# A graph convolution's range sums: two tables with zeros behind each range, added by the node stage

## The chip, the core and the metric

The kernel runs on one core of a Trainium2 chip. The metric is the device time of one execution in microseconds; a time is the median of its runs. A core has TensorE (PE, with its weight loads, PEld), VectorE (DVE), ScalarE (ACT), GpSimd (POOL) and SyncE (SP), each with an instruction stream of its own, and sixteen DMA engines. The streams meet only at semaphores.

## The reference

Two layers of a graph network on 12,500 nodes of 256 features with 212,500 edges (100,000 pairs in both directions and a loop at each node), which are sorted by destination. Everything is float32. The first layer, cut to what matters here, is:

```python
src, dst = src[argsort(dst)], sorted(dst)
x_s, x_v = split(node_input)                 # 64 scalars, 64 vectors of 3
w = silu(edge_scalars @ fc_w1) @ fc_w2       # 4 x 64 weights of an edge
mid = products of w, edge_attr and lin1(x)[src]   # 8 x 64 values of an edge
agg = segment_sum(mid, dst, n)               # the sum over a node's edges
x1 = layernorm(lin2(agg) + self_connection(x) ...)
```

A second layer (attention over the same edges, then a layer norm) follows. The change lies in how `segment_sum` is stored and read again.

## The kernel before

`project_sources` (line 167) computes `y_rows`, the projected features that the edges gather, and a fit test over the edge lists by which `gnn` picks this way of working. Then `convolve_in_order` (line 749) runs the first layer, and `attend_in_order` the second.

The convolution takes the sorted edges in *tiles* of 128. Three tiles are a *range* (a "sub" in the code, `RUN = 3`), four ranges a *group* of 12 tiles, three groups a *turn* (`SUB_TURN`). There are 556 ranges, 139 groups and 47 turns. A range's edges fall on few nodes: its sums have 32 rows, starting at the range's first node.

Per tile POOL gathers 128 rows of 1 KB into `xg` (line 977); it may run ten tiles (`LEAD`) ahead of PE's sums, and waits for `agg_done`, which PE raises after every pair of tiles. Per pair DVE makes the products `mids` (lines 1347, 1352), and per tile the selection matrix `sel` (line 1332). PE adds a tile with four matmuls into one of two PSUM banks (`add_up`, line 1027, eight instructions with the weights' loads), the even ranges into one bank and the odd ones into the other, and after each pair computes the edge weights of a later pair (`weigh`, line 1007) and, twice per group, the hidden layer (`hidden`, line 994).

Neighbouring ranges can share rows: the last nodes of one are the first of the next. Before, a range's sums are complete only with what the range before left for those rows: `hand_on` (line 1044) adds the previous range's copied sums through `hand_col`, four more matmuls at the end of each range, and waits for ScalarE's copy of that previous range. ScalarE copies the bank out (`copy_out`, line 1198) when `summed` says so, and SP stores it (lines 876 and 878, 64 and 16 KB) into `sub_sum_rows`. Later ranges write over shared rows, so each store waits until the one before has landed (`stored`).

The *node stage* takes 256 nodes at a time, one pair of 128 per turn, 45 inside the loop and 4 behind it (the tail). SP loads the rows (`load_sums`, line 895, 640 KB), DVE folds them (`fold`, lines 1365 and 1366), PE turns them (line 1057), adds the node's own part (lines 1067, 1070), turns the normed rows (line 1079) and projects them (line 1087). These steps sit at fixed places in the pairs of a turn. Every engine's order is written out by hand; there is no scheduler.

Of the kernel before, what the change touches and what calls it, by code (L numbers as in the profile page):

```python
# [20 lines left out]
I32 = mybir.dt.int32  # L21
# [3 lines left out]
P = 128  # L25
NODES = 12500
EDGES = 212500
# [29 lines left out]
SUBS = SUB_GROUPS * GROUP_SUBS  # L57
TURN_SUBS = SUB_TURN * GROUP_SUBS
# [108 lines left out]
def project_sources(nc, io, c, y, att):  # L167

    DEEP = 4
    with Phase(nc, "lin1") as ph:  # L170
# [25 lines left out]
        with nc.Block(no_gpsimd_drain=True) as block:  # L196
# [30 lines left out]
            def _(dve):  # L227
# [30 lines left out]
                dve.wait_ge(fitted, 4)  # L258
                nc.vector.tensor_tensor(c["late"][:], c["late"][:], c["sub_first"][:, TURN_SUBS::TURN_SUBS],
                                        ALU.subtract).then_inc(fitted, 1)  # L260
                dve.wait_ge(fitted, 5)
                for n, of in enumerate(("reach", "step", "sub_reach", "sub_step", "late")):
                    nc.vector.tensor_reduce(c["spans"][:, n:n + 1], c[of][:], AX, ALU.max).then_inc(fitted, 1)
                dve.wait_ge(fitted, 10)
# [6 lines left out]
                dve.wait_ge(fitted, 13)  # L271
                nc.vector.tensor_scalar(c["spans"][:, 2:4], c["spans"][:, 2:4], float(WINDOW // ROWS), None,
                                        ALU.mult).then_inc(fitted, 1)
                dve.wait_ge(fitted, 14)
                nc.vector.tensor_reduce(c["fit_f"][:], c["spans"][:], AX, ALU.max).then_inc(fitted, 1)
                dve.wait_ge(fitted, 15)
# [472 lines left out]
def convolve_in_order(nc, io, c, y, sums, x1, xpa, att, kept):  # L749
# [10 lines left out]
    with Phase(nc, "sub", kept) as ph:  # L760
# [12 lines left out]
        row_no = ph.sb("row_no", [P, 1])  # L773
        hand = ph.sb("hand", [P, SUBS])
        step_f = ph.sb("step_f", [P, SUBS])
        start_b = c["sub_start_b"]
        mask = ph.sb("mask", [P, 4])

        hand_col = ph.sb("hand_col", [P, SUB_TURN, GROUP_SUBS, P])
# [22 lines left out]
        numbered, stepped, set_up = ph.sem("numbered"), ph.sem("stepped"), ph.sem("set_up")  # L802
# [5 lines left out]
        hand_done, agg_done, summed = ph.sem("hand_done"), ph.sem("agg_done"), ph.sem("summed")  # L808
        copied = ph.sem("agg_copied")
        stored = ph.sem("stored")  # L810
# [3 lines left out]
        proj_out = [ph.sem(f"proj_out{n}") for n in range(2)]  # L814
        folded, turned, turned_copied = ph.sem("folded"), ph.sem("turned"), ph.sem("turned_copied")
# [10 lines left out]
        def stored_subs(n):  # L826

            return 32 * (n + 1)
# [17 lines left out]
        with nc.Block(no_gpsimd_drain=True) as block:  # L846
            @block.sync
            def _(sp):
# [59 lines left out]
                def weights():  # L908
# [10 lines left out]
                    for at in (NODES_PAD - P, NODES_PAD):  # L919
                        sp.dma_start(sums[at:at + P, :], zeros[:]).then_inc(stored, 16)  # L920
# [40 lines left out]
            def _(pool):  # L961
                for m in range(4):
                    nc.gpsimd.iota(row_no[ROWS * m:ROWS * (m + 1)], [[0, 1]], base=0, channel_multiplier=1,
                                   allow_small_or_imprecise_dtypes=True).then_inc(numbered, 1)

# [20 lines left out]
            def _(pe):  # L986
# [24 lines left out]
                def add_up(g, b, i, k):  # L1011
# [18 lines left out]
                    if is_pair(i, 0) and b == 0:  # L1030
                        mm.then_inc(agg_done, 1)
# [2129 lines left out]
```

## Time and profile before

| | |
|---|---|
| timed, median of 3 runs | 4499.56 us (4498.87 to 4500.8) |
| the profiled execution's span | 5824.1 us |
| PE busy in it | 4650.5 us (80%) |
| PE weight loads | 2943.9 us (51%) |
| DVE busy | 3605.8 us (62%) |
| ScalarE busy | 1536.9 us (26%) |
| POOL busy | 3218.0 us (55%) |
| convolution's gathers | 86.9 to 2890.3 us |
| attention's gathers | 2950.3 to 5745.2 us |

The profiled execution takes longer than the timed ones. Its durations of single instructions and the distances between instructions that wait for nothing can be read; its waits belong to that execution alone. "PE" matmuls overlap one another, so that several groups can be busy at the same time.

### The profile page before, as it was taken

The numbers are of one execution on the slowest core, as the hardware profiler recorded it, in microseconds if no ns is written. First come the engines' busy times: TensorE is split into PE (matmuls) and PEld (weight loads), VectorE is DVE, ScalarE is ACT, GpSimd is POOL, SyncE is SP. The second block draws the span as 40 slices with busy tenths as digits, with TensorE's granted clock in tenths as the row PEclk, the third lists the DMA queues.
The fourth block names the chain that finished last, engine by engine and source line by source line (L and its number), as shares of the span: only waits on it lengthen the run. The fifth ranks groups of instructions, "written<-read, shape, count | busy, mean of one in ns | idle before, by whom it ended". The sixth has DMA issues, their size and how long they took to land. (4 is left out here: it accounts for less than half of the span.)

```text
span 5824.1 us, 116189 instructions
## 1 busy us (share of the span) xinstructions
PE 4650.5 (80%) x33992; PEld 2943.9 (51%) x33992; DVE 3605.8 (62%) x10598; ACT 1536.9 (26%) x3203; POOL 3218.0 (55%) x3385
## 2 busy tenths in 40 slices
PE   6888888888888888888847777777777777777777
PEld 4444444444444444444435665555556555565555
DVE  3566666666666666666526666666666666666666
ACT  3121222212222222222213333333333333333333
POOL 3555555555555555555445555555555555555552
PEclk8999999999999999999967777777777777777777
DMA  6444444444444444444433333333333333333331
GB/s 228 126 127 122 132 125 127 129 123 135 122 130 127 125 132 122 130 126 124 135 94 95 90 93 94 93 92 91 94 92 91 94 93 93 93 92 94 95 92 52
DMA packets 410283, 649.87 MB, mean 112 GB/s; under 512 B 138008, under 2 KB 270442, under 8 KB 410204
## 3 DMA queue, kind: packets, MB, share of 16 engines
q0 software_dynamic: 161120, 444.76, 27.5%
q1 hardware_dynamic: 249084, 204.19, 11.6%
q8 instruction: 32, 0.52, 0.0%
q14 instruction: 47, 0.39, 0.0%
HBM read 546.95 MB, written 101.68 MB: 111 GB/s over the span
## 5 line engine op out<-in xcount | busy, mean ns | idle before, releaser
L977 POOL DMA_INDIRECT sub_xg<-y_rows,sub_meta x1668 | 1599.1, 959 | 1208.1 <-PE sub_a L1027 558.7
L2342 POOL DMA_INDIRECT ord_xg<-xpa_rows,ord_meta x1666 | 1597.6, 959 | 1201.8 <-PE ord_a L2410 548.0
L2410 PE MATMUL ord_a<-ord_xg,ord_sel 128*128 128x264 f32 x3332 | 1330.0, 542 | 91.5 <-DVE ord_xg L2773 66.5
L1027 PE MATMUL sub_a<-sub_mids,sub_sel 128*32 128x128 f32 (+1 forms) x13344 | 1119.7, 312 | 311.8 <-issue 215.3
L2410 PEld LDWEIGHTS ord_a<-ord_xg,ord_sel 128*128 128x128 f32 x3332 | 834.9, 275 | 255.8 <-DVE ord_xg L2773 76.1
L1347 DVE TENSOR_TENSOR sub_mids<-sub_w,sub_xg 128x256 f32<-128x256 f32 x834 | 351.1, 421 | 983.7 <-remote 790.2
L1027 PEld LDWEIGHTS sub_a<-sub_mids,sub_sel 128*32 128x32 f32 x13344 | 463.0, 110 | 810.8 <-issue 545.8
L1352 DVE TENSOR_TENSOR sub_mids<-sub_w,sub_xg 128x384 f32<-128x384 f32 x1668 | 844.4, 548 | 0.0
L2358 PE MATMUL ord_s<-ident,ord_sel 128*128 128x128 f32 x1666 | 348.2, 337 | 569.7 <-ACT ord_sel_t L2476 539.6
L1007 PE MATMUL sub_w<-sub_fc,sub_ht 64*128 64x256 f32 x3336 | 611.8, 438 | 11.0 <-issue 10.7
L2358 PEld LDWEIGHTS ord_s<-ident,ord_sel 128*128 128x128 f32 x1666 | 244.3, 172 | 709.5 <-issue 684.5
L1198 ACT ACTIVATE sub_agg_s<-sub_a 128x256 f32<-128x256 f32 x556 | 213.4, 384 | 1388.6 <-remote 983.5
L2476 ACT ACTIVATE ord_sel_t<-ord_s 128x512 f32<-128x512 f32 x476 | 258.9, 544 | 1177.4 <-remote 831.1
L1044 PE MATMUL sub_a<-sub_agg_s,sub_hand_col 128*32 128x128 f32 (+1 forms) x4440 | 514.0, 307 | 63.5 <-issue 55.4
L2773 DVE TENSOR_TENSOR ord_xg<-ord_xg,ord_prob 128x1024 f32<-128x1024 f32 x476 | 510.5, 1072 | 0.0
L1332 DVE SCALAR_TENSOR_TENSOR sub_sel<-sub_dve,sub_rel,sub_meta 128x128 f32<-128x128 f32 x1668 | 500.9, 343 | 0.2 <-issue 0.2
L2369 PEld LDWEIGHTS ord_i<-ord_ai,ord_sel_t 128*128 128x128 f32 x3332 | 474.9, 225 | 12.5
L2369 PE MATMUL ord_i<-ord_ai,ord_sel_t 128*128 128x8 f32 x3332 | 458.8, 278 | 0.0
L1007 PEld LDWEIGHTS sub_w<-sub_fc,sub_ht 64*128 64x128 f32 x3336 | 264.3, 189 | 373.1 <-issue 361.7
L2636 DVE COPY ord_broken_t<-ord_m 8x256 f32<-8x256 f32 x119 | 49.0, 412 | 434.8 <-remote 418.4
L994 PE MATMUL sub_h<-sub_es,sub_fc 128*128 128x384 f32 x556 | 267.7, 564 | 36.7 <-DMA sub_fc<-in_fc_w_dram 15.2
L1044 PEld LDWEIGHTS sub_a<-sub_agg_s,sub_hand_col 128*32 128x32 f32 x4440 | 207.9, 112 | 168.1 <-issue 85.1
(206 smaller groups left out, 4433.2 us busy)
## 6 DMA issues: line engine op xcount, KB each, us to landing
sub_sum_rows<-sub_agg_s SPq DMA_DIRECT2D x556, 64.0 KB
sub_node_rows<-sub_sum_rows SPq DMA_DIRECT2D x49, 640.0 KB, 5.6
sub_xg<-y_rows,sub_meta POOLq DMA_INDIRECT x1668
ord_xg<-xpa_rows,ord_meta POOLq DMA_INDIRECT x1666
ord_x_rows<-x_rows SPq DMA_DIRECT2D x119, 128.0 KB
out_dram<-ord_res SPq DMA_DIRECT2D x119, 128.0 KB
xpa_rows<-sub_proj SPq DMA_DIRECT2D x49, 264.0 KB, 2.2
lin_xt<-in_x_t_dram SPq DMA_DIRECT2D x14, 896.0 KB, 10.1
```

The source lines that it names most:

```text
L977: nc.gpsimd.indirect_dma_start(xg[:, b, k], None, y, bass.IndirectOffsetOnAxis(ids[:, b, 0, k:k + 1], 0))\
L1007: mm = nc.tensor.matmul(psum_w[:, 2 * (u % 2) + h, 0:4 * MUL], ht[part, b, u], fc2[part], start=True, stop=True, skip_group_check=True)
L1027: mm = nc.tensor.matmul(a[ROWS * m:ROWS * (m + 1), 0:w].rearrange("p (q f) -> p q f", f=MUL), sel[:, b, k, m], of, start=(j == 0), stop=False,
L1044: mm = nc.tensor.matmul(psum_a[s % 2][part, 0:w], hand_col[:, b, s, part], before[:, 0:w], start=False, stop=True, skip_group_check=True)
L1332: a = nc.vector.scalar_tensor_tensor(out=sel[:, b, k], in0=ramp.unsqueeze(1).to_broadcast(shape), scalar=rel[:, b, k:k + 1], in1=ea[:, b, ...
L1347: nc.vector.tensor_tensor(mids[:, d:d + 2, 0::7], w[:, :, 0:2], xg[:, b, 2 * u:2 * u + 2, 0:MUL].unsqueeze(2).to_broadcast([P, 2, 2, MUL]) ...
L1352: a = nc.vector.tensor_tensor(mids[:, d + h, 1:7].rearrange("p (q c) f -> p q c f", q=2), w[:, h, 2:4].unsqueeze(2).to_broadcast(shape), x ...
L2342: nc.gpsimd.indirect_dma_start(xg[:, b, k], None, xpa, bass.IndirectOffsetOnAxis(ids[:, b, k:k + 1], 0))\
L2358: last_mm = nc.tensor.transpose(psum_s[:, k % 4], sel[:, b, k], c["ident"][:])
L2369: last_mm = nc.tensor.matmul(psum_i[:, k * HEADS:(k + 1) * HEADS], sel_t[:, k], ai[:, b], start=True, stop=True, skip_group_check=True)
L2410: mm = nc.tensor.matmul(psum_a[b % 2][:, 0:WIDE], sel[:, b, k], xg[:, b, k], start=(k == 0), stop=(k == TILES - 1 and not has(i, b, -1)), ...
L2773: nc.vector.tensor_tensor(x, x, prob[:, k0:k1].unsqueeze(3).to_broadcast([P, k1 - k0, HEADS, HEAD_DIM]), ALU.mult).then_inc(msg_done, k1 - k0)
```

## The change

There are two tables, `sub_sum_rows0` for the even ranges and `sub_sum_rows1` for the odd ones. A store writes a range's 32 rows into its table and, with a third DMA (line 884 after), 32 rows of zeros behind them. It waits only for the landing of the store before it in the same table. `hand_on`, `hand_col`, `place_hands` and their set-up are gone. PE's last `add_up` of an even range raises `evens_summed`; an odd range ends with a pair of tiles, so `agg_done` serves. The node stage loads the same 256 rows from both tables (two DMAs of 640 KB, line 903), and DVE adds them (line 1329, 128x1280) and waits for that add before it folds. The fit test has a sixth difference (`sub_third`), and the first and last 128 rows of both tables are zeroed at the start.

```diff
+                nc.vector.tensor_tensor(c["sub_third"][:], c["sub_last"][:, 0:FULL_SUBS - 2],
+                                        c["sub_first"][:, 2:FULL_SUBS], ALU.subtract).then_inc(fitted, 1)
...
+        loop_odds = ph.sb("loop_odds", [P, 2, 5, P])
+        spare = [xg[:, 1, 0:5], xg[:, 1, 5:10], xg[:, 2, 0:5]]
+        node_odds = [loop_odds[:]] + [r.rearrange("p k f -> p (k f)").rearrange("p (j q f) -> p j q f", j=2, q=5)
+                                      for r in spare]
...
+                    table, landed = sums[n % 2], stored[n % 2]
                     wait_alone(sp, copied, GROUP_SUBS * g + n + 1)
-                    wait_alone(sp, stored, stored_subs(GROUP_SUBS * g + n))
+                    wait_alone(sp, landed, stored_of(GROUP_SUBS // 2 * g + n // 2))
                     at = sp.snap(starts[GROUP_SUBS * b + n], min_val=0, max_val=NODES)
-                    rows = sums[bass.ds(at, ROWS), :]
+                    rows = table[bass.ds(at, ROWS), :]
                     sp.dma_start(rows[:, 0:8 * MUL].rearrange("r (m f) -> m r f", m=4),
-                                 agg_s[:, b, n, 0:2 * MUL]).then_inc(stored, 16)
-                    sp.dma_start(rows[:, 8 * MUL:], agg_s[0:ROWS, b, n, 2 * MUL:]).then_inc(stored, 16)
+                                 agg_s[:, b, n, 0:2 * MUL]).then_inc(landed, 16)
+                    sp.dma_start(rows[:, 8 * MUL:], agg_s[0:ROWS, b, n, 2 * MUL:]).then_inc(landed, 16)
+                    sp.dma_start(table[bass.ds(at + ROWS, ROWS), :], zeros[0:ROWS]).then_inc(landed, 16)
...
-                    wait_alone(sp, stored, stored_subs(subs))
-                    sp.dma_start(node_rows[:, buf].rearrange("p j q f -> p (j q f)"), pair_rows(sums, n))\
-                        .then_inc(sums_in[buf], 16)
+                    for d in range(2):
+                        wait_alone(sp, stored[d], stored_of(subs // 2))
+                        to = node_odds[buf] if d else node_rows[:, buf]
+                        sp.dma_start(to.rearrange("p j q f -> p (j q f)"), pair_rows(sums[d], n))\
+                            .then_inc(sums_in[buf], 16)
...
-                    for at in (NODES_PAD - P, NODES_PAD):
-                        sp.dma_start(sums[at:at + P, :], zeros[:]).then_inc(stored, 16)
+                    for d in range(2):
+                        for at in (0, NODES_PAD - P):
+                            sp.dma_start(sums[d][at:at + P, :], zeros[:]).then_inc(stored[d], 16)
...
-                                              sel[:, b, k, m], of, start=(j == 0), stop=False,
+                                              sel[:, b, k, m], of, start=(j == 0), stop=(j == RUN - 1),
...
-                def hand_on(g, b, i, s):
...
-                            mm = nc.tensor.matmul(psum_a[s % 2][part, 0:w], hand_col[:, b, s, part], before[:, 0:w],
-                                                  start=False, stop=True, skip_group_check=True)
...
-                    act.wait_ge(summed, n + 1)
...
+                    if s % 2 == 0:
+                        act.wait_ge(evens_summed, GROUP_SUBS // 2 * g + s // 2 + 1)
+                    else:
+                        act.wait_ge(agg_done, SUB_TILES * g + RUN * (s + 1))
...
-                    dve.wait_ge(sums_in[buf], 16 * times)
+                    if j == 0:
+                        dve.wait_ge(sums_in[buf], 32 * times)
+                        nc.vector.tensor_tensor(node_rows[:, buf], node_rows[:, buf], node_odds[buf],
+                                                ALU.add).then_inc(both_added, 1)
                     if not first:
                         dve.wait_ge(turned, 2 * n + j - 1)
+                    if j == 0:
+                        dve.wait_ge(both_added, n + 1)
...
-    sub_sums = scratch("sub_sum_rows", [TABLE, SUM_WIDE])
+    sub_sums = [scratch(f"sub_sum_rows{n}", [TABLE, SUM_WIDE]) for n in range(2)]
```

PE's order in the early groups, before: each line is a run of equal instructions, with the tile written and those read. The sums of a range's last tile (line 1027) are followed by the hand-over (line 1044).

```order
L1027 MATMUL sub_a<-sub_mids,sub_sel 32x128 x3
L1027 MATMUL sub_a<-sub_mids,sub_sel 32x256
L1044 MATMUL sub_a<-sub_agg_s,sub_hand_col 32x128 x3
L1044 MATMUL sub_a<-sub_agg_s,sub_hand_col 32x256
L1027 MATMUL sub_a<-sub_mids,sub_sel 32x128 x3
L1027 MATMUL sub_a<-sub_mids,sub_sel 32x256
L1007 MATMUL sub_w<-sub_fc,sub_ht 128x256 x2
L994 MATMUL sub_h<-sub_es,sub_fc 128x384
```

The same place on PE after the change, where line 1032 is the sums and line 1012 the weights.

```order
L1032 MATMUL sub_a<-sub_mids,sub_sel 32x128 x3
L1032 MATMUL sub_a<-sub_mids,sub_sel 32x256
L1032 MATMUL sub_a<-sub_mids,sub_sel 32x128 x3
L1032 MATMUL sub_a<-sub_mids,sub_sel 32x256
L1012 MATMUL sub_w<-sub_fc,sub_ht 128x256 x2
L999 MATMUL sub_h<-sub_es,sub_fc 128x384
```

The hand-over between the two tiles is gone, and nothing else moved on PE.

SP's order at the end of a turn, before: the last store, the table of range starts, the node stage's load.

```order
L876 DMA sub_sum_rows<-sub_agg_s 4x32x128
L878 ISA
L878 DMA sub_sum_rows<-sub_agg_s 32x128
L867 TENSOR_LOAD sub_first
L895 DMA sub_node_rows<-sub_sum_rows 128x1280
```

SP at that place after the change.

```order
L881 DMA sub_sum_rows<-sub_agg_s 4x32x128
L883 ISA
L883 DMA sub_sum_rows<-sub_agg_s 32x128
L884 ISA
L884 DMA sub_sum_rows<-sub_zeros 32x640
L871 TENSOR_LOAD sub_first
L903 DMA sub_node_rows<-sub_sum_rows 128x1280
L903 DMA sub_loop_odds<-sub_sum_rows 128x1280
```

Each store has one transfer more (line 884), and the node stage's load has a second one right behind it.

DVE's order where the node stage folds, after the change (lines 1313 and 1318 are the products, line 1298 the selection, lines 1336 and 1337 the fold).

```order
L1318 TENSOR_TENSOR sub_mids<-sub_w,sub_xg 128x384 x2
L1298 SCALAR_TENSOR_TENSOR sub_sel<-sub_dve,sub_rel,sub_meta 128x128 x2
L1329 TENSOR_TENSOR sub_node_rows<-sub_node_rows,sub_loop_odds 128x1280
L1336 TENSOR_REDUCE sub_fold_rows<-sub_node_rows 128x64
L1337 COPY sub_fold_rows<-sub_node_rows 128x192
L1336 TENSOR_REDUCE sub_fold_rows<-sub_node_rows 128x64
L1337 COPY sub_fold_rows<-sub_node_rows 128x192
L1313 TENSOR_TENSOR sub_mids<-sub_w,sub_xg 128x2x2x64
```

The add (line 1329) stands ahead of the two folds; the products of the next pair stand behind all of it.

## Rows read from the trace of the kernel before

**Rows 1.** The page's head: the profiled execution's span.
```profile
span 5824.1 us, 116189 instructions
```
**Rows 2.** Windows: us; PE, PEld, DVE, ACT, POOL busy; granted clock, DMA share, GB/s.
```profile
87.00:2890.00 2803.00, 2368.96 (x23548) 1201.70 (x23548) 1742.00 (x5128) 575.44 (x1275) 1598.13 (x1667) 0.97 0.43 127
...
2950.00:5745.00 2795.00, 2131.46 (x9492) 1618.81 (x9493) 1777.36 (x5199) 867.86 (x1727) 1596.67 (x1665) 0.75 0.34 93
```
**Rows 3.** PE's timeline from 1504: start, duration, engine, line, operation, tiles, count.
```profile
1504.16 0.66 PE L1079 MATMUL sub_h<-ident,sub_out 128*128 128x128 f32 x4
1504.74 1.07 PE L1027 MATMUL sub_a<-sub_mids,sub_sel 128*32 128x128 f32 x16
1505.74 0.70 PE L1007 MATMUL sub_w<-sub_fc,sub_ht 64*128 64x256 f32 x4
1506.38 1.18 PE L1087 MATMUL sub_h<-w_proj,sub_out_t 128*128 128x272 f32 x4
1507.49 0.42 PE L1027 MATMUL sub_a<-sub_mids,sub_sel 128*32 128x128 f32 x7
...
1508.92 0.70 PE L1007 MATMUL sub_w<-sub_fc,sub_ht 64*128 64x256 f32 x4
```
**Rows 4.** PE's timeline at two other places: the hidden layer, a node pair's own part.
```profile
99.21 0.91 PE L994 MATMUL sub_h<-sub_es,sub_fc 128*128 128x384 f32 x2
100.05 0.64 PE L1027 MATMUL sub_a<-sub_mids,sub_sel 128*32 128x128 f32 x8
...
2023.32 1.16 PE L1067 MATMUL sub_h<-lin,sub_rows_t 128*128 128x128 f32 x8
...
2026.19 1.07 PE L1027 MATMUL sub_a<-sub_mids,sub_sel 128*32 128x128 f32 x16
```
**Rows 5.** The gathers by line: durations in ns, first and last start, POOL's idle time.
```profile
L977 POOL DMA_INDIRECT sub_xg<-y_rows,sub_meta x1668: 954/959/1266, 86.9 to 2890.3; - x186
...
  PE sub_a L1027: 558.7, 308
...
L2342 POOL DMA_INDIRECT ord_xg<-xpa_rows,ord_meta x1666: 954/960/1024, 2950.3 to 5745.2; - x186
```
**Rows 6.** POOL's timeline: the first and the last of four gathers in a row.
```profile
1511.24 0.96 POOL L977 DMA_INDIRECT sub_xg<-y_rows,sub_meta  x1 [1.34 <-remote]
...
1515.03 0.96 POOL L977 DMA_INDIRECT sub_xg<-y_rows,sub_meta  x1 [0.30 <-issue]
```
**Rows 7.** The hand-over's group on the page: busy us, mean ns, idle before.
```profile
L1044 PE MATMUL sub_a<-sub_agg_s,sub_hand_col 128*32 128x128 f32 (+1 forms) x4440 | 514.0, 307 | 63.5 <-issue 55.4
```
**Rows 8.** DVE's groups by form: busy us, mean ns, idle before.
```profile
L2773 DVE TENSOR_TENSOR ord_xg<-ord_xg,ord_prob 128x1024 f32<-128x1024 f32 x238 | 288.5, 1212 | 0.0
...
L1310 DVE TENSOR_TENSOR sub_rel<-sub_meta,sub_start_b 128x12 f32<-128x12 int32 x139 | 23.0, 165 | 22.1 <-issue 22.1
```
**Rows 9.** SP's queue around a node pair's load.
```profile
1497.88 0.11 SPq L895 DMA_DIRECT2D sub_node_rows<-sub_sum_rows  x1
...
1504.47 0.56 SPq L876 DMA_DIRECT2D sub_sum_rows<-sub_agg_s  x1
```
**Rows 10.** DVE's timeline: that pair's fold, and the tail's first fold.
```profile
1517.47 0.37 DVE L1365 TENSOR_REDUCE sub_fold_rows<-sub_node_rows 128x64 f32<-128x192 f32 x1
...
2902.00 0.37 DVE L1365 TENSOR_REDUCE sub_fold_rows<-sub_node_rows 128x64 f32<-128x192 f32 x1 [1.48 <-DMA sub_node_rows<-sub_sum_rows]
```
**Rows 11.** The page's DMA queue of stores and loads, and the load's landing.
```profile
q1 hardware_dynamic: 249084, 204.19, 11.6%
...
sub_node_rows<-sub_sum_rows SPq DMA_DIRECT2D x49, 640.0 KB, 5.6
```
**Rows 12.** Windows: the six microseconds around the gathers of rows 6.
```profile
1511.00:1517.00 6.00, 4.28 (x47) 1.86 (x39) 2.94 (x9) 0.63 (x3) 3.83 (x4) 1.00 0.60 189
```
**Rows 13.** POOL and DVE at the start of the convolution.
```profile
90.90 1.27 POOL L977 DMA_INDIRECT sub_xg<-y_rows,sub_meta  x1 [0.30 <-issue]
...
90.60 0.74 DVE L1291 TENSOR_TENSOR sub_step_f<-sub_start_b 128x555 f32<-128x555 f32 x1
```

More of the change, by code:

```diff
@@ L57 @@
 SUBS = SUB_GROUPS * GROUP_SUBS
+FULL_SUBS = math.ceil(EDGES / SUB)
 TURN_SUBS = SUB_TURN * GROUP_SUBS
@@ L807, in convolve_in_order @@
         rel_done, sel_done, mids_done = ph.sem("rel_done"), ph.sem("sel_done"), ph.sem("mids_done")
-        hand_done, agg_done, summed = ph.sem("hand_done"), ph.sem("agg_done"), ph.sem("summed")
+        agg_done, evens_summed = ph.sem("agg_done"), ph.sem("evens_summed")
         copied = ph.sem("agg_copied")
-        stored = ph.sem("stored")
+        stored = [ph.sem(f"stored{n}") for n in range(2)]
         sums_in = [ph.sem(f"sums_in{n}") for n in range(TAIL_PAIRS)]
@@ L824, in has, with stored_of @@
             return type(i) is not int or 0 <= SUB_TURN * i + b + d < SUB_GROUPS
-        def stored_subs(n):
-            return 32 * (n + 1)
+        def stored_of(n):
+            return 48 * n + 32
         def sums_pair(i):
@@ L961, in _ @@
             def _(pool):
-                for m in range(4):
-                    nc.gpsimd.iota(row_no[ROWS * m:ROWS * (m + 1)], [[0, 1]], base=0, channel_multiplier=1,
-                                   allow_small_or_imprecise_dtypes=True).then_inc(numbered, 1)
                 def turn(i):
@@ L1027, in add_up @@
                         mm = nc.tensor.matmul(a[ROWS * m:ROWS * (m + 1), 0:w].rearrange("p (q f) -> p q f", f=MUL),
-                                              sel[:, b, k, m], of, start=(j == 0), stop=False,
+                                              sel[:, b, k, m], of, start=(j == 0), stop=(j == RUN - 1),
                                               skip_group_check=True)
-                    if is_pair(i, 0) and b == 0:
-                        mm.then_inc(agg_done, 1)
-                    elif k % 2 == 1:
+                    if k % 2 == 1:
                         mm.then_inc(agg_done, 2)
-                def hand_on(g, b, i, s):
-                    if s > 0 or has(i, b, -1):
-                        if s == 0:
-                            pe.wait_ge(hand_done, g + 1)
-                        pe.wait_ge(copied, GROUP_SUBS * g + s)
-                        before = agg_s[:, b if s > 0 else (b - 1) % SUB_TURN, (s - 1) % GROUP_SUBS]
-                        for m in (1, 2, 3, 0):
-                            part, w = slice(ROWS * m, ROWS * (m + 1)), 4 * MUL if m == 0 else 2 * MUL
-                            mm = nc.tensor.matmul(psum_a[s % 2][part, 0:w], hand_col[:, b, s, part], before[:, 0:w],
-                                                  start=False, stop=True, skip_group_check=True)
-                        mm.then_inc(summed, 1)
-                    else:
-                        pe.wait_ge(hand_done, 1)
-                        pe.wait_ge(agg_done, RUN)
-                        pe.nop().then_inc(summed, 1)
+                    elif j == RUN - 1:
+                        mm.then_inc(evens_summed, 1)
                 def turn_sums(n, j, buf, bank):
@@ L1192, in copy_out @@
                 def copy_out(g, b, i, s):
-                    n = GROUP_SUBS * g + s
-                    act.wait_ge(summed, n + 1)
-                    if s == 0 and has(i, b, -SUB_TURN):
-                        act.wait_ge(stored, stored_subs(GROUP_SUBS * (g - SUB_TURN + 1)))
+                    if s % 2 == 0:
+                        act.wait_ge(evens_summed, GROUP_SUBS // 2 * g + s // 2 + 1)
+                    else:
+                        act.wait_ge(agg_done, SUB_TILES * g + RUN * (s + 1))
+                    if s < 2 and has(i, b, -SUB_TURN):
+                        act.wait_ge(stored[s], stored_of(GROUP_SUBS // 2 * (g - SUB_TURN + 1)))
                     nc.scalar.activation(agg_s[:, b, s], psum_a[s % 2][:, 0:4 * MUL], ACT.Copy).then_inc(copied, 1)
@@ L1313, in place @@
                         ALU.subtract).then_inc(rel_done, 1)
-                def place_hands(g, b, early):
-                    if not early:
-                        dve.wait_ge(summed, GROUP_SUBS * (g - SUB_TURN + 1))
-                    shape = [P, GROUP_SUBS, 4]
-                    nc.vector.tensor_tensor(
-                        hand_col[:, b, :, ::ROWS], hand[:, bass.ds(GROUP_SUBS * g, GROUP_SUBS)].unsqueeze(2).to_broadcast(shape),
-                        mask[:].unsqueeze(1).to_broadcast(shape), ALU.mult).then_inc(hand_done, 1)
                 def select(g, b, k):
@@ L1437, in turn @@
                             products(g, b, i, u)
-                            if u == 2 and more:
-                                place_hands(g + 1, after, not has(i, b, 1 - SUB_TURN))
                             if more:
@@ L3054, in gnn @@
             "sub_reach": keep("sub_reach", [1, SUBS]), "sub_step": keep("sub_step", [1, SUBS - 1]),
-            "spans": keep("spans", [1, 5]), "late": keep("late", [1, LOOP_PAIRS + 1]), "span": keep("span", [1, 1], I32),
+            "sub_third": keep("sub_third", [1, FULL_SUBS - 2]),
+            "spans": keep("spans", [1, 6]), "late": keep("late", [1, LOOP_PAIRS + 1]), "span": keep("span", [1, 1], I32),
             "fit_f": keep("fit_f", [1, 1]), "fit": keep("fit", [1, 1], I32),
```

41 lines of the change are left out of this document (12 added, 29 removed).

## The prediction

> **What bounds the kernel now.** I read the span, then the windows, then the timelines of single engines. The profiled span is 5824.1 us [rows 1], the median of the timed runs 4499.56 us: the recorded execution is 1.294 times as long. So no share of its idle time can be carried over, and the sum has to be built from something that recording does not stretch. That is the distance between starts of instructions that wait for nothing: it repeats to 0.01 us all over the trace.
>
> The windows give two stages of nearly equal length, convolution 87 to 2890 and attention 2950 to 5745 [rows 2]; the diff touches the first only. In it PE is busy 2368.96 of 2803 us, POOL 1598.13, DVE 1742.00. A group (12 tiles, 139 groups) takes 20.1 us there.
>
> PE's floor. A pair of tiles without a hand-over takes 1504.74 to 1505.74 = 1.00 us from its first matmul to the weights' matmul behind it; a pair in which a range ends, 1507.49 to 1508.92 = 1.43 [rows 3]. Weights: 1505.74 to 1506.38 = 0.64. A normed turn 1504.16 to 1504.74 = 0.58; a projection 1506.38 to 1507.49 = 1.11. Hidden: 99.21 to 100.05 = 0.84; own part of a node pair: 2023.32 to 2026.19 = 2.87 [rows 4]. The turn of sums is four transposes like the normed turn; I take 0.58. A group has 2 plain pairs, 4 pairs that end a range, 6 weights, 2 hidden: 2.00 + 5.72 + 3.84 + 1.68 = 13.24 us. A node pair has 2 turns of sums, one own part, one normed turn, 2 projections: 1.16 + 2.87 + 0.58 + 2.22 = 6.83 us, 45 of them in the loop. 139 x 13.24 + 45 x 6.83 = 2148 us.
>
> POOL's floor. Its gathers are 1668 here and 1666 in attention [rows 5]. Back to back, four of them span 1511.24 to 1515.03 from the first start to the last [rows 6]: 3.79 for three, 1.263 us apart. 1668 x 1.263 = 2107 us, and 2104 in attention.
>
> Against the timed run: outside both rows of gathers lie 86.9 at the start, 2950.3 - 2890.3 = 60.0 between, 5824.1 - 5745.2 = 78.9 behind [rows 5], in all 225.8. 4499.56 - 225.8 = 4274 is left for the two stages. Attention cannot be under 2104, so convolution has at most 2170; it cannot be under 2148. So unrecorded it sits on PE's floor with POOL's floor 41 us below it. I take the middle, 2159: 11 over PE's floor.
>
> **The change part by part.** *Hand-over removed (line 1044 and its column, line 1321).* 1.43 - 1.00 = 0.43 us on PE, 555 times: 239 us. By busy time it is more, 514.0 us for 4440 matmuls [rows 7], but the timeline shows them running over one another, so the distance of starts counts. Its wait for ScalarE's copy goes too. PE's floor falls from 2148 to 1909 us, 13.7 us per group instead of 15.5.
>
> What is late next is POOL: 2107 us, 15.2 per group, untouched by the edit. So of 239 us only the part down to POOL's floor can show: 2148 - 2107 = 41. I keep the same 11 us over the floor: convolution 2118, gain 41. For the leftover over the floor the ends are 0 and 22 (the room found above), so the gain lies between 30 and 63 as long as POOL's floor holds.
>
> *Column work on DVE removed (line 1321 and its set-up):* 139 operations as short as the subtraction of line 1310, 0.165 us [rows 8], so some 23 us of DVE, which is not the bound; I count 0.
>
> *Node stage's add.* One 128x1280 add per node pair. The nearest row, 128x1024, takes 1.212 us [rows 8]; by elements 1.52 us. 49 x 1.52 = 74 us. In the loop, DVE after the change has (1742.00 - 23 + 68)/139 = 12.9 us of work per group under POOL's 15.2; that cover hides 45 adds. In the turn it is one lump ahead of the products; PE has then 15.2 - 13.7 = 1.5 us per group to make it good, and gathers run up to ten tiles ahead. If the cover went, it would cost the 68 us. Its two inputs are loads of 640 KB, the second right behind the first. In the recorded turn the load is issued at 1497.88 [rows 9] and folded at 1517.47 [rows 10], and landing takes 5.6 us [rows 11]; a second 5.6 behind it fits into these 19.6 us, also when the turn shrinks to 45.5 us (three groups of 15.2) and the room with it to some 15: 15 - 11 leaves 4. Ahead of the turn: 0. In the tail nothing hides it: the first fold waited 1.48 us for its load already [rows 10]. There I charge 4 adds, 6 us, and 2 to 5.6 us for the second load; +8 us, between 0 (all in DVE's idle time) and 12.
>
> *Stores.* SP now issues three transfers per range, not two, and two loads per pair, not one. A transfer's issue costs 0.56 us on SP's queue [rows 9]; with the third, at most 1.7 us per store, 7 per group under 15.2. A store now waits for the landing two ranges back, not one, so that wait can only shrink. Queued behind SP's stores are the loads of edge ids and scalars for a group three ahead, and the node loads, with the 4 us of room just shown: 0, and the tail's charge above. ScalarE's copy now waits for PE directly, not for the hand-over: earlier, 0.
>
> *Traffic.* Zero rows: 32 x 640 x 4 bytes = 82 KB, 556 times, 45.5 MB; second loads 49 x 655 KB, 32.1 MB; together 77.7 MB. The queue that carries this kind moved 204.19 MB in 11.6% of 5824.1 us [rows 11]: 77.7 MB are 257 us of all sixteen engines, 1.85 per group. The DMA share is 0.43 of 20.1 us [rows 2], 8.7 per group; after, 10.5 of 15.2, so 0.69. Sixteen engines are not full; but a gather's packets queue among the zeros, and it lands later. From below the price is 0: gathers run up to ten tiles ahead, 12.6 us of POOL, so one that lands a little later stops nobody. From above it is the whole 257 us, which would undo everything. I take 0: in 1511 to 1517 the share is 0.60 already and gathers start 1.26 us apart [rows 6, 12]; the other end is a rival.
>
> *Start.* Two more zeroing transfers, a sixth fit test, three short DVE instructions; no gather waits for the new zeros. +1, with less set-up on DVE -2: -1.
>
> Sum: -41 + 8 - 1 = -34, 4499.6 - 34 = 4466. In the recorded execution PE is the late one more often (POOL idles 558.7 us for its sums [rows 5]), so the span should lose more: between 34 and 239, I say some 150, to 5674.
>
> *A rule against it.* At the start the gather of 90.90 takes 1.27 instead of 0.96 us, beside a DVE subtraction with both inputs in the state buffer (90.60, 0.74 us) [rows 13]; but 139 small subtractions of that kind, 0.165 us each [rows 8], leave the gathers' median at 0.959 and the maximum of all at 1.266 [rows 5]. The Trainium skill, page "SBUF — State Buffer", section "Who interferes with whom", says that such a two-input DVE instruction contends with a GpSimd instruction that reads, and that whoever comes first holds the shared pair while the other is blocked. By that rule each new add could hold a gather's issue for its whole length; its price is worked out in the second rival, from rows.
>
> **The rivals.** *Larger gain.* Gathers may issue faster when nothing is recorded; then the floor of 2107 is a fiction and PE's 1909 is next. For: POOL waits for PE in the trace. Against: nothing in the rows puts two gathers closer than 1.26, and attention, with the same gathers, is recorded as long as the convolution. The end is 4499.6 - 239 + 7 = 4268; this case covers 4268 to 4425.
>
> *Slower, by the add on POOL's path.* POOL is then the bound, so what holds a gather is not hidden. Price per add from 0.31 (the gather of 90.90) to 1.52 us (the add's length): 14 to 68 us for 45. Alone it leaves 4480 to 4534; it ends over 4500 if an add holds POOL for more than 34/45 = 0.76 us. Against: 139 subtractions without a mark.
>
> *No gain, by traffic.* The zeros delay gathers by over 34 us in all, 0.25 us per group, and products wait for them. For: a share of 0.69 on average, where 0.60 is the most that rows show. Against: the ten tiles' lead. Time 4495 to 4515; at the full 257 us it would be 4723, which I hold remote.
>
> *PE's clock.* It was granted 0.97 in convolution and 0.75 in attention, where PE is busy 76% [rows 2]. With less for PE to do the convolution might fall to that level: 13.7 x 0.97/0.75 = 17.7 us per group over POOL's 15.2, some 139 x 2.5 = 350 us, 4810. Against: 13.7 of 15.2 us is 90% busy.
>
> That the change does not do what it says: the fit test could send the kernel to its other branch; the new difference asks only that a range's last node lies before the first of the range two on, and destinations are sorted, with 17 edges to a node and 384 to a range. Under 1%.
>
> **How the numbers follow.** Forecast, POOL's floor takes over, 4430 to 4490: 0.60. Larger gain: 0.10. Add on POOL's path: 0.11, of it 0.03 still faster, 0.03 same, 0.05 slower. No gain: 0.15, of it 0.08 same, 0.07 slower. Clock: 0.03; other branch and unforeseen waits: 0.01. A measurement of this kernel can tell about 0.2%, 9 us, from no change. Faster 0.60 + 0.10 + 0.03 = 0.73; same 0.11; slower 0.05 + 0.07 + 0.04 = 0.16. The range 4410 to 4515 leaves out most of the larger gain (0.09), the add's far end (0.03), clock and the rest (0.06): 0.18.
>
> **What would show it.** Right: line 1044 gone; range-ending pairs 1.00 us from start to start like the others; gathers' idle time for PE's sums well under 558.7 and more of them 1.26 apart; the add 49 times at about 1.5 us with no gather lengthened beside it; DMA share per group up by a fifth; clock still near 0.97. Wrong: gathers closer than 1.26 (larger gain), DVE's products waiting for gathers far more than before (traffic), gathers of 1.3 us and over beside the adds (port), or a time under 4410, by which convolution was not on POOL's floor.

## The result, and the profile after

The changed kernel takes 4451.95 us against 4499.22 us before: a ratio of 0.9889 (95% interval 0.9875 to 0.9903), 47 us less. The forecast was 4466, 34 us less.

This time the recorded execution lasts as long as the timed ones. The page's head after, and the group of the gathers (line 982 after, 977 before), answer to [rows 1, 5]:

```profile
span 4452.3 us, 108195 instructions
PE 3996.4 (90%) x29552; PEld 2534.7 (57%) x29552; DVE 3650.5 (82%) x10502; ACT 1557.2 (35%) x3203; POOL 3246.0 (73%) x3381
...
L982 POOL DMA_INDIRECT sub_xg<-y_rows,sub_meta x1668 | 1629.7, 977 | 575.0 <-issue 448.6
```

Most of POOL's idle time now ends by "issue", the pause of 0.30 us between gathers; the 558.7 us that it waited for PE's sums in the record before [rows 5] are 63.4. Those are 195 waits of 0.33 us each, hardly more than 195 pauses, so PE no longer holds POOL up. By line (durations in ns, first and last start in us, then the idle time), and the same stretch as a window (columns as in [rows 2]):

```profile
L982 POOL DMA_INDIRECT sub_xg<-y_rows,sub_meta x1668: 952/957/2312, 86.2 to 2226.9; - x186
its engine sat idle before it (us, times) until:
  issue: 448.6, 1472
  PE sub_a L1032: 63.4, 195
...
L2310 POOL DMA_INDIRECT ord_xg<-xpa_rows,ord_meta x1666: 952/957/1152, 2303.4 to 4405.2; - x186
...
86.20:2226.90 2140.70, 1953.26 (x19132) 987.76 (x19132) 1790.06 (x5024) 590.87 (x1275) 1628.69 (x1667) 0.98 0.68 201
```

The convolution is a row of gathers without a hole: 1667 distances in 2140.7 us, 1.284 each, where back to back is 1.261. PE's timeline at a group's first two pairs, a plain one and then one in which a range ends, shows both equally short: 1127.40 to 1128.40 and 1129.87 to 1130.87, 1.00 us each, against 1.43 for a range-ending pair in [rows 3].

```profile
1127.40 1.07 PE L1032 MATMUL sub_a<-sub_mids,sub_sel 128*32 128x128 f32 x16
1128.40 0.70 PE L1012 MATMUL sub_w<-sub_fc,sub_ht 64*128 64x256 f32 x4
...
1129.87 1.07 PE L1032 MATMUL sub_a<-sub_mids,sub_sel 128*32 128x128 f32 x16
1130.87 0.70 PE L1012 MATMUL sub_w<-sub_fc,sub_ht 64*128 64x256 f32 x4
```

What is left over 1.261 is not spread out. The longest gather takes 2.312 us, and the lengthened ones stand beside the new add. POOL's and DVE's timelines at one node pair, and then at the next:

```profile
253.61 0.96 POOL L982 DMA_INDIRECT sub_xg<-y_rows,sub_meta  x1 [0.30 <-issue]
254.87 2.17 POOL L982 DMA_INDIRECT sub_xg<-y_rows,sub_meta  x1 [0.30 <-issue]
257.35 0.96 POOL L982 DMA_INDIRECT sub_xg<-y_rows,sub_meta  x1 [0.30 <-issue]
...
254.73 1.48 DVE L1329 TENSOR_TENSOR sub_node_rows<-sub_node_rows,sub_loop_odds 128x1280 f32<-128x1280 f32 x1
...
300.23 0.96 POOL L982 DMA_INDIRECT sub_xg<-y_rows,sub_meta  x1 [0.30 <-issue]
301.49 1.23 POOL L982 DMA_INDIRECT sub_xg<-y_rows,sub_meta  x1 [0.30 <-issue]
...
300.40 1.49 DVE L1329 TENSOR_TENSOR sub_node_rows<-sub_node_rows,sub_loop_odds 128x1280 f32<-128x1280 f32 x1
```

The add runs from 254.73 to 256.21; the gather that began at 254.87 ends at 257.04, 0.83 us after the add, nearly its own 0.96. At the next pair the gather of 300.23 began before the add and is not held; the one of 301.49 began in it and ends at 302.72, again 0.83 us after the add's end. So a gather that begins in an add loses what is left of the add, less 0.13 us. Over the whole trace each of the loop's 45 adds lengthens one gather, by this sum to within 0.01 us. All gathers together are 1629.7 - 1668 x 0.957 = 33.4 us longer than undisturbed: some 0.74 us for each of 45 adds.

### The profile page after: what moved, and what is told of

The parts are those of the page before. It is cut to its first block and busy times, and to the rows that moved or that the text cites. A ratio compares the mean times of both kernels' runs of the same rounds, so it can differ in the third digit from the quotient of the medians.

```text
span 4452.3 us, 108195 instructions
## 1 busy us (share of the span) xinstructions
PE 3996.4 (90%) x29552; PEld 2534.7 (57%) x29552; DVE 3650.5 (82%) x10502; ACT 1557.2 (35%) x3203; POOL 3246.0 (73%) x3381
## 5 line engine op out<-in xcount | busy, mean ns | idle before, releaser
L982 POOL DMA_INDIRECT sub_xg<-y_rows,sub_meta x1668 | 1629.7, 977 | 575.0 <-issue 448.6
L2378 PE MATMUL ord_a<-ord_xg,ord_sel 128*128 128x264 f32 x3332 | 1146.0, 479 | 118.0 <-DVE ord_xg L2741 117.2
L1032 PE MATMUL sub_a<-sub_mids,sub_sel 128*32 128x128 f32 (+1 forms) x13344 | 908.9, 309 | 177.5 <-DVE sub_mids L1318 174.6
L2378 PEld LDWEIGHTS ord_a<-ord_xg,ord_sel 128*128 128x128 f32 x3332 | 724.6, 239 | 258.1 <-DVE ord_xg L2741 129.4
L1032 PEld LDWEIGHTS sub_a<-sub_mids,sub_sel 128*32 128x32 f32 x13344 | 409.2, 110 | 600.6 <-DVE sub_mids L1318 308.4
L1313 DVE TENSOR_TENSOR sub_mids<-sub_w,sub_xg 128x256 f32<-128x256 f32 x834 | 351.1, 421 | 319.3 <-DMA sub_xg<-y_rows,sub_meta 246.5
L2337 PEld LDWEIGHTS ord_i<-ord_ai,ord_sel_t 128*128 128x128 f32 x3332 | 442.3, 213 | 7.7
L2326 PE MATMUL ord_s<-ident,ord_sel 128*128 128x128 f32 x1666 | 282.6, 288 | 57.5 <-ACT ord_sel_t L2444 56.9
L2326 PEld LDWEIGHTS ord_s<-ident,ord_sel 128*128 128x128 f32 x1666 | 192.7, 146 | 196.8 <-issue 183.3
L1174 ACT ACTIVATE sub_ht<-sub_h 128x384 f32<-128x384 f32 x278 | 136.3, 490 | 468.5 <-PE sub_h L999 463.7
L2560 DVE TENSOR_TENSOR ord_sel<-ord_rel,ord_dve 128x1792 f32<-128x1792 f32 x119 | 240.6, 2022 | 14.6
L2585 DVE TENSOR_TENSOR_SCAN ord_ahead<-ord_dve,ord_own 128x128 f32<-128x128 f32 x238 | 100.5, 422 | 73.2 <-ACT ord_own L2435 50.5
```

Of the source, the lines that this page charges most:

```text
L982: nc.gpsimd.indirect_dma_start(xg[:, b, k], None, y, bass.IndirectOffsetOnAxis(ids[:, b, 0, k:k + 1], 0))\
L1313: nc.vector.tensor_tensor(mids[:, d:d + 2, 0::7], w[:, :, 0:2], xg[:, b, 2 * u:2 * u + 2, 0:MUL].unsqueeze(2).to_broadcast([P, 2, 2, MUL]) ...
L2326: last_mm = nc.tensor.transpose(psum_s[:, k % 4], sel[:, b, k], c["ident"][:])
L2337: last_mm = nc.tensor.matmul(psum_i[:, k * HEADS:(k + 1) * HEADS], sel_t[:, k], ai[:, b], start=True, stop=True, skip_group_check=True)
L2378: mm = nc.tensor.matmul(psum_a[b % 2][:, 0:WIDE], sel[:, b, k], xg[:, b, k], start=(k == 0), stop=(k == TILES - 1 and not has(i, b, -1)), ...
```

## The experiments

Each kernel was timed four or five times beside the kernel before, the first one once. A ratio is to the kernel before as timed beside it.

**The kernel before, recorded again** (no edit).

> The kernel before, unchanged, for a second recorded execution. Theory (before sits on PE, 30 to 45 us over PE's floor of 2148, with the hand-over's 0.43 us at each range's end): time 4499 +- 5; if this recording is not stretched, gathers of the convolution from 86 to about 2280 (2190 us), POOL's idle time ended by PE's sums, not by issue, and line 1044's distance of starts 0.43. Rival (before was bound by the store's wait for landings): SP waits for landings and ScalarE's copies wait for stores in most ranges.

4503 us, and a span of 4501.6 this time. So the first recording was stretched, for a reason that the traces don't show, and this one is the base for the rest. Its gathers, its convolution as a window, and SP's waits:

```profile
L977 POOL DMA_INDIRECT sub_xg<-y_rows,sub_meta x1668: 952/957/1255, 86.3 to 2286.6; - x186
...
  PE sub_a L1027: 117.4, 181
...
86.30:2286.60 2200.30, 2145.95 (x23570) 1156.94 (x23571) 1743.32 (x5128) 593.05 (x1275) 1600.63 (x1668) 1.00 0.55 161
...
SPq L112 <- DMA sub_sum_rows<-sub_agg_s: 580.6, 442, 9.6
```

PE is busy 2145.95 of 2200.3 us (the floor worked out ahead was 2148): the bound was PE, with 54 us of holes. POOL's 181 waits for PE's sums, 117.4 us, are 0.65 us each, twice the pause; after the change they are hardly longer than it. But SP waits for the landing of a store 442 times, 580.6 us, a wait that the stretched record showed as 66 us: the chain of stores was nearly late too.

**The hand-over alone taken out of the kernel before.**

```diff
                                 add_up(g, b, i, k)
-                                if k % RUN == RUN - 1:
-                                    hand_on(g, b, i, k // RUN)
```

> The kernel before without the hand-over's matmuls and waits alone; one table, the same stores, no zeros, no add (the shared rows' contributions from the range before are left out of the sums). Theory (0.43 us of PE per range was the whole gain, and POOL's gathers at 1.261 us are next): convolution falls to 1667 x 1.261 = 2102, so 4410 to 4420. Rival (part of the gain came from the two tables' looser wait for landings): 4440 or more, and SP's waits hold the copies. Rival (PE was not the bound): 4499.

4446 us, 0.9865 (0.985 to 0.988): 61 us less, not the 85 to 95 expected; the first rival has it. The recorded execution, 4459.5 us, is the longest of the four. SP's and DVE's waits say what came next:

```profile
SPq L112 <- DMA sub_sum_rows<-sub_agg_s: 790.3, 499, 5.3
...
DVE sub_fold_rows L1366 <- DMA sub_node_rows<-sub_sum_rows: 94.0, 34, 15.1
```

Nearly every store waits for the one before, so the node rows behind them in SP's queue are asked for late, and DVE waits for them 94.0 us at the fold, 78.9 of it in the loop, with the products queued behind it. In the record of the whole change DVE does not wait there in the loop. So the rest of the change, the two tables, is worth something of its own.

**The change without its add.**

```diff
-                        nc.vector.tensor_tensor(node_rows[:, buf], node_rows[:, buf], node_odds[buf],
-                                                ALU.add).then_inc(both_added, 1)
```

> The changed kernel without the node stage's add (the odd table is loaded but its sums are left out). Theory (the add holds the gather's issue, 45 gathers lengthened by 33.9 us in all): 4452 - 34 - about 4 in the tail = 4412 to 4420, and no gather over 1.1 us in the loop. Rival (the 38 us over 1667 x 1.261 come from traffic): 4448 to 4452, gathers as before.

4412 us, 0.9795 (0.9782 to 0.9808). No gather is held (maximum 1.085, in the start), and 1667 of them take 2106.8 us, 1.264 apart: POOL's floor to 5 us.

```profile
L982 POOL DMA_INDIRECT sub_xg<-y_rows,sub_meta x1668: 951/957/1085, 85.6 to 2192.4; - x186
...
L2306 POOL DMA_INDIRECT ord_xg<-xpa_rows,ord_meta x1666: 952/957/1160, 2261.2 to 4362.5; - x186
```

So in the recorded executions the add costs 33.9 us in the convolution (2140.7 against 2106.8) and 7.7 between the stages (76.5 against 2261.2 - 2192.4 = 68.8).

**The add as a reduction** over evens and odds in one tile, out to a third (the loop's alone).

```diff
-                        nc.vector.tensor_tensor(node_rows[:, buf], node_rows[:, buf], node_odds[buf],
-                                                ALU.add).then_inc(both_added, 1)
...
+                            nc.vector.tensor_reduce(
+                                both_rows[:].rearrange("p j q f -> p (j q f)"),
+                                node_rows[:, 0::TAIL_PAIRS].rearrange("p d j q f -> p (j q f) d"), AX,
+                                ALU.add).then_inc(both_added, 1)
...
```

> The changed kernel with the loop's add as one reduction over the pair of loads (one input stream, about 2.7 us instead of 1.48); the tail's adds as they were. Theory (it is the two inputs in the state buffer that hold POOL): 4452 - 34 = 4416 to 4422 although DVE works longer, and gathers beside it at 0.96. Rival (any long DVE operation there delays gathers, through the products): 4452 to 4475.

4521 us, 1.0037 (1.0023 to 1.0051): the time was a miss, the mechanism not. No gather is held (maximum 1.086), yet POOL waits for PE's sums 205.1 us, not 63.4, because the reduction takes 2.85 us and the products stand behind it:

```profile
L1336 DVE TENSOR_REDUCE sub_both_rows<-sub_node_rows 128x1280 f32<-128x2560 f32 x46 | 131.0, 2848 | 0.0
...
L982 POOL DMA_INDIRECT sub_xg<-y_rows,sub_meta x1668: 952/957/1086, 83.7 to 2288.6; - x186
...
  PE sub_a L1032: 205.1, 362
```

So there are two prices on a long DVE operation in the loop: what it holds of POOL, and its length as a lump ahead of the products. The add pays the first; a lump 1.37 us longer pays the second, and it was dearer: 2204.9 us of convolution against 2140.7.

**The add in six pieces** between other DVE operations, three in each of two pairs; each fold follows its own three.

```diff
+                    part = slice((0, 214, 427, 640)[piece], (0, 214, 427, 640)[piece + 1])
+                    evens = node_rows[:, buf, j].rearrange("p q f -> p (q f)")[:, part]
+                    odds = node_odds[buf][:, j].rearrange("p q f -> p (q f)")[:, part]
+                    nc.vector.tensor_tensor(evens, evens, odds, ALU.add).then_inc(both_added, 1)
...
                                     select(g + 1, after, k)
+                                    if pieces:
+                                        add_piece(i - 1, u - 1, 0, i, 1 + k % 2)
```

> The changed kernel with each node pair's add cut into six pieces of 213 or 214 elements (about 0.32 us each), each between other DVE operations, three in the second pair of the group and three in the third; in the tail six pieces on end. Theory (an add holds a gather's issue for what is left of it beyond the 0.30 us between gathers): pieces hold almost nothing, 4452 - 30 = 4416 to 4426, gathers' total 1600 us instead of 1629.7. Rival (the whole DVE time, which grows by 0.4 us per pair, is what counts): 4452 to 4470.

4425 us, 0.9831 (0.9817 to 0.9844). A piece takes 0.36 to 0.42 us, DVE has more to do than with one add (1806.56 us against 1790.06), and still 2201.5 - 86.9 = 2114.6 us are enough; the gathers' total falls from 1629.7 to 1602.6.

```profile
255.12 0.42 DVE L1332 TENSOR_TENSOR sub_node_rows<-sub_node_rows,sub_loop_odds 128x214 f32<-128x214 f32 x1
255.72 0.36 DVE L1332 TENSOR_TENSOR sub_node_rows<-sub_node_rows,sub_loop_odds 128x213 f32<-128x213 f32 x1
256.26 0.37 DVE L1332 TENSOR_TENSOR sub_node_rows<-sub_node_rows,sub_loop_odds 128x213 f32<-128x213 f32 x1
...
255.12 0.96 POOL L982 DMA_INDIRECT sub_xg<-y_rows,sub_meta  x1 [0.30 <-issue]
256.38 1.08 POOL L982 DMA_INDIRECT sub_xg<-y_rows,sub_meta  x1 [0.30 <-PE sub_a L1032]
...
L982 POOL DMA_INDIRECT sub_xg<-y_rows,sub_meta x1668 | 1602.6, 961 | 576.8 <-issue 428.3
```

The gather at 256.38 begins 0.12 us into the third piece and loses 0.12 us; the one at 254.87 above lost 1.21. By the sum above a piece can take at most 0.24 to 0.29 us from a gather, a whole add 1.35. Length alone is not it. A selection (line 1298) takes 0.34 us, nearly as long as a piece, but has one of its two inputs (`ramp`) in PSUM, and none of the 306 gathers of this record that began in one, with over 0.13 us of it left, is longer for it:

```profile
224.53 0.60 DVE L1298 SCALAR_TENSOR_TENSOR sub_sel<-sub_dve,sub_rel,sub_meta 128x128 f32<-128x128 f32 x2
...
224.67 0.96 POOL L982 DMA_INDIRECT sub_xg<-y_rows,sub_meta  x1 [0.30 <-issue]
```

**A second add** of zeros behind the first.

```diff
...
+                        both_in = node_rows[:, buf].rearrange("p j q f -> p j (q f)")
+                        nc.vector.tensor_tensor(both_in, both_in,
+                                                zeros[:].unsqueeze(1).to_broadcast([P, 2, SUM_WIDE]),
+                                                ALU.add).then_inc(both_added, 1)
...
```

> The changed kernel with a second add of the same size (zeros) behind each node pair's add. Theory (two inputs in the state buffer hold POOL): a second gather is held for up to 1.18 us, or the same one for longer, plus the lump on DVE as in the run with the reduction (2.85 us there cost about 100 us with no gather held): 4520 to 4580, with more than 70 us of lengthened gathers. Rival (only the lump counts): 4500 to 4530, held gathers as with one add, 34 us.

4534 us, 1.0072 (1.0059 to 1.0086). Here the rival holds, though the time is in the theory's range: gathers' total is 1625.0 us, no more held than with one add. The convolution takes 2297.6 - 86.3 = 2211.3 us, 71 more than with one add, and POOL's waits for PE's sums grow from 63.4 to 171.3 us, so the 71 us come from the lump, as with the reduction.

```profile
L982 POOL DMA_INDIRECT sub_xg<-y_rows,sub_meta x1668 | 1625.0, 974 | 650.4 <-issue 416.0
...
L982 POOL DMA_INDIRECT sub_xg<-y_rows,sub_meta x1668: 951/957/2229, 86.3 to 2297.6; - x186
...
  PE sub_a L1032: 171.3, 338
```

**Two tables, but one chain of stores.**

```diff
                     wait_alone(sp, landed, stored_of(GROUP_SUBS // 2 * g + n // 2))
+                    wait_alone(sp, stored[(n + 1) % 2], stored_of(GROUP_SUBS // 2 * g + n // 2 + n % 2))
```

> The changed kernel, but each store waits for the landing of the store before it in either table, as it did before the change with one. Theory (the run without the hand-over alone stopped at 4446 and not 4412 because SP's chain of stores held the node loads): SP's stores again follow landing by landing, with three transfers each; 4485 to 4600, DVE waits for the node rows. Rival (the tables' looser wait is worth nothing): 4452.

4756 us, 1.0569 (1.0554 to 1.0583), more than expected. Every store follows the landing of the last, and DVE waits for its rows at 45 of the 46 adds that read the odd tile, 268.0 us:

```profile
SPq L113 <- DMA sub_sum_rows<-sub_zeros: 736.7, 475, 6.9
...
DVE sub_node_rows L1330 <- DMA sub_loop_odds<-sub_sum_rows: 268.0, 45, 8.8
```

**The zeros stored twice**, the second time into tables that nobody reads.

```diff
                     sp.dma_start(table[bass.ds(at + ROWS, ROWS), :], zeros[0:ROWS]).then_inc(landed, 16)
+                    sp.dma_start(dump[n % 2][bass.ds(at + ROWS, ROWS), :], zeros[0:ROWS]).then_inc(landed, 16)
```

> The changed kernel with a fourth transfer per store: the same 80 KB of zeros into a table of their own that nobody reads (45.5 MB more). Theory (traffic is absorbed by the ten tiles' lead): 4452 to 4462, gathers as before, DVE waiting somewhat longer for gathered rows than 246.5 us. Rival (the added traffic is on the path): 4475 or more, POOL waiting for PE's sums.

4452 us, 0.9892 (0.9877 to 0.9907): 45.5 MB more change nothing. DVE's wait for gathered rows did not grow (197.1 us against 246.5). The convolution as a window has the same length at a DMA share of 0.74:

```profile
86.30:2226.60 2140.30, 1946.78 (x19147) 985.90 (x19148) 1792.70 (x5025) 591.05 (x1275) 1622.90 (x1667) 0.98 0.74 222
```

**The add put into the kernel before**, over zeros.

```diff
+                    if j == 0:
+                        both_in = node_rows[:, buf].rearrange("p j q f -> p j (q f)")
+                        nc.vector.tensor_tensor(both_in, both_in,
+                                                zeros[:].unsqueeze(1).to_broadcast([P, 2, SUM_WIDE]),
+                                                ALU.add).then_inc(both_added, 1)
```

> The kernel before with an add of zeros (two inputs in the state buffer, 128x1280, as the change's add) ahead of each node pair's fold; nothing else changed. Theory (a held gather costs only where POOL is the bound; before, POOL waits for PE's sums for 117 us and PE for products, so the add counts by its delay of the products): 0.5 to 2 us per turn as with the lumps of the other runs, 4525 to 4590, gathers held only here and there. Rival (the add is hidden where PE is the bound): 4501 to 4510.

4545 us, 1.0099 (1.0083 to 1.0114): 45 us for the add, also where PE is the bound; the convolution takes 2321.7 - 87.1 = 2234.6 us, 34 more than without. The time was as expected; "only here and there" was not, for the gathers are held more than after the change, 1648.0 - 1668 x 0.957 = 52 us, of which the kernel before has 5 without the add. What part of the 34 us is held gathers and what the lump ahead of the products, this run doesn't separate.

```profile
L978 POOL DMA_INDIRECT sub_xg<-y_rows,sub_meta x1668 | 1648.0, 988 | 590.5 <-issue 487.7
...
L978 POOL DMA_INDIRECT sub_xg<-y_rows,sub_meta x1668: 951/957/2190, 87.1 to 2321.7; - x186
```

**Eight tiles ahead, not ten** (`LEAD = 8` in the changed kernel).

> The changed kernel with POOL allowed eight tiles ahead of PE's sums, not ten. Theory (at 1.261 us a gather ten tiles are 12.6 us, and the way from a gather's issue to PE's sums takes nearly all of it; the lumps on DVE show through when it is gone): POOL waits for PE's sums by more than 63 us, 4500 to 4700. Rival (the lead has room): 4452 to 4460.

4521 us, 1.0042 (1.0029 to 1.0056). POOL waits for PE's sums 122.0 us instead of 63.4, and the gathers of the convolution span 2198.0 us instead of 2140.7. So the ten tiles' lead has little to spare, which fits that lumps on DVE show.

```profile
L982 POOL DMA_INDIRECT sub_xg<-y_rows,sub_meta x1668: 951/957/2279, 86.6 to 2284.6; - x186
...
  PE sub_a L1032: 122.0, 254
```

**The split add, with the tail's pieces ahead of DVE's wait for PE.**

```diff
+                    if e + 1 < TAIL_PAIRS:
+                        for j in range(2):
+                            for piece in range(3):
+                                add_piece(tail[e + 1][0], j, tail[e + 1][1], tail[e + 1][2], piece)
                     add_x(n, buf, times, psum_w[:, 2 + e % 2], False)
```

> The split add of before, and in the tail the pieces for the next pair ahead of DVE's wait for PE instead of behind it. Theory (DVE idles 5 to 7 us there in each step, and the three adds of 1.5 us lie on the tail's chain): the stretch between the two rows of gathers falls from 75 to about 70 us, 4420. Rival (the tail hangs on SP's loads): 4425.

4419 us, 0.9819 (0.9805 to 0.9832), the fastest of all that store every sum. The interval overlaps the split add's, but the traces agree with the medians: from the convolution's last gather, 2199.7, to the attention's first, 2268.5, it is 68.8 us, against 2276.4 - 2201.5 = 74.9. That is as short as in the change without its add.

```profile
L982 POOL DMA_INDIRECT sub_xg<-y_rows,sub_meta x1668: 951/957/1193, 86.6 to 2199.7; - x186
...
L2327 POOL DMA_INDIRECT ord_xg<-xpa_rows,ord_meta x1666: 952/957/1161, 2268.5 to 4370.3; - x186
```

## Why the prediction was right, step by step

- **PE's floor before, 2148 us from distances of starts:** right where PE was the bound. The second recording has PE busy for 2145.95 us. Busy time is only a stand-in for the floor: after the change, where PE waits for products, it is 1953.26 us against the 1909 of the same sum.
- **POOL's floor, 2107 us, taking over:** right. Without the add the convolution takes 2106.8.
- **How far before sat above PE's floor, 11 us:** wrong, and the largest error. It was 2200.3 - 2148 = 52. The 225.8 us outside the gathers came from the stretched record; in the second recording they are 86.3 + 64.5 + 47.0 = 198 (gathers of the attention 2351.1 to 4454.6), most of it 47.0 instead of 78.9 behind the last gather. The 28 us belong to the convolution, and halving the room that was left hid the rest. A stretched record was used for a difference that it could not give.
- **The gain of the convolution, 41 us:** measured 2200.3 - 2140.7 = 59.6, as the difference of two errors: 41 more to win (52 over the floor before, not 11), and 34 us over POOL's floor after (2140.7 - 2106.8), where the forecast kept 11 and had none of it for held gathers. That the second error takes back half of the first is luck, and the time owes its nearness to the forecast to it; that POOL's floor takes over is not luck.
- **The add on POOL's path:** written as a rival at 14 to 68 us and given one chance in nine; it came true at 33 us in the loop, beside the forecast case, and with it a sign of being wrong that the prediction named: 40 gathers of 1.3 us and over beside the adds. The argument against it, 139 short subtractions without a mark, was wrong by length: a gather loses what is left of the DVE operation, less 0.13 us, so an operation of 0.165 us can take some 0.03 us at most, one of 1.48 us up to 1.35. The Trainium skill, page "SBUF — State Buffer", section "Who interferes with whom", gave the right rule. The traces agree with it on the two rules that they reach: a DVE addition with both inputs there holds a gather (0.96 to 2.17 us), and a reduction, which that section says never contends, holds none in 2.85 us.
- **"That cover hides 45 adds", room by busy time per group:** wrong in kind. DVE has 2.3 us per group to spare, but a lump ahead of the products has to fit into the gathers' lead, and that lead is nearly used up: three runs (reduction, second add, eight tiles' lead) are 69 to 82 us slower than the change, with more waits for PE's sums.
- **The looser wait on SP, counted 0:** wrong. Taking the hand-over out alone gives 61 us, and the whole change without the add 92; 31 us are left for the two tables. That the chain of stores is what held the first of the two is supported by SP's waits (790.3 us), DVE's at the fold (94.0), and by the one-chain run, which has the third transfer as well; two tables without zeros were not tried, since the rows between would be undefined.
- **Traffic at 0:** right, with the share forecast at 0.69 and measured at 0.68. The sign named for it, products waiting for gathers far more than before, is there all the same (246.5 us against 19.6 in the second recording): it comes with POOL as the bound, and with still more traffic the wait is 197.1 us.
- **PE's clock:** granted 0.98, the higher level, as before.
- **The record's span, 5674:** not met (4452.3), as the second recording is not stretched.

- **The tail, +8 us:** measured 76.5 - 64.5 = 12.0, the far end of 0 to 12. Of these, 7.7 us go with the adds, which lie on the tail's chain (without them the stretch is 68.8), and 4.3 are left for the rest. The second load was not issued right behind the first, as I had it, but when the last store into the odd table ahead of it had landed. Such a wait is not new: before, the loads went out 2297.57 - 2286.6 = 11.0 us after the last gather's start, and now the second one goes out 12.6 us after it. SP's queue and the first fold's add, and last SP's queue in the second recording of before:

```profile
2229.55 0.59 SPq L903 DMA_DIRECT2D sub_node_rows<-sub_sum_rows  x1
2239.47 0.36 SPq L903 DMA_DIRECT2D sub_xg<-sub_sum_rows  x1
...
2243.42 1.49 DVE L1329 TENSOR_TENSOR sub_node_rows<-sub_node_rows,sub_xg 128x1280 f32<-128x1280 f32 x1 [3.09 <-DMA sub_xg<-sub_sum_rows]
...
2297.57 1.28 SPq L895 DMA_DIRECT2D sub_node_rows<-sub_sum_rows  x3
```

In sum the spans fall by 4501.6 - 4452.3 = 49.3 us: convolution -59.6, between the stages +12.0, the rest -1.7.

## What to carry to other kernels

When one engine's floor lies just above another's, work out both from distances of starts before costing an edit: for the engine that bound, they were right here to 0.1%, where waits and stretches outside were not; compare the span with the timed runs first, and record again if they differ. Once an engine issues back to back, ask of every new instruction elsewhere whether it holds that engine, and cut what does into short pieces with other work between. A wait that an edit loosens can be a bound that the next step would have met.

## What the runs showed of the hardware that was not expected

- An indirect gather's instruction on GpSimd, 0.957 us undisturbed, is held for up to 1.36 us more by a DVE addition of 1.48 us with two inputs in the state buffer: it ends 0.83 us after the addition if it began in it, and is not held if it began first. The split add's pieces (0.36 to 0.42 us) held 52 gathers by 0.11 us on average.
- Two such additions behind each other held no more in all (1625.0 us of gathers) than one (1629.7): POOL then waits for PE's sums instead.
- The reduction of pairs took 2.85 us for 1280 outputs, the addition of the same data 1.48.
- 78 MB more traffic, and 123 MB with the zeros stored twice, left the gathers' pace unchanged at DMA shares of 0.68 and 0.74.
- A DVE operation with one tensor as input can hold a gather too. In the second recording of before, the normalisation (line 1406, 0.41 us each) held 41 gathers by 0.11 us on average:

```profile
336.91 0.74 DVE L1406 TENSOR_SCALAR sub_out<-sub_pre,sub_mean_var,sub_rstd 128x256 f32<-128x256 f32 x2
...
337.08 1.08 POOL L977 DMA_INDIRECT sub_xg<-y_rows,sub_meta  x1 [0.30 <-issue]
```
